# Attention on one Trainium2 core: ten probability buffers and a regrouped last batch, and values of own heads only

## The diff under test

In the first attention the list of probability buffers shrinks from twelve to ten; the third and fourth of the copies that held projected queries and keys are no longer among them, and a wait for their transfer goes. In the last batch the t scores use six PSUM banks instead of three (the nat banks are free by then), and the eight halves of a group's four heads are issued in one turn, first halves of all heads, then second halves; the half that used to be left for the next turn is issued with its own group.

In the second attention a strip's value matmul uses only the weight columns of that strip's four heads, 32 columns instead of 128. A batch's eight blocks then fit in 256 columns of the bank, so there is one value product and one VectorE product per batch; VectorE reads each value four times by broadcast and multiplies by a mask of 128 x 4. The loop's order changes too: the output product moves one step later and stands right behind the scores, and VectorE does the softmax ahead of the gate, and the normalisation ahead of the statistics.

```diff
-        prob = [r.take(512) for _ in range(8)] + [qk_c[side][c] for c in range(2) for side in range(2)]
+        prob = [r.take(512) for _ in range(8)] + [qk_c[side][0] for side in range(2)]
...
+        LAST = 16 * (NB - 1)
+        LAST_BANK = [T_BANK[1], NAT_BANK[2], NAT_BANK[0], T_BANK[2], T_BANK[0], NAT_BANK[1]]
+
+        def t_bank(fill):
+            return T_BANK[fill % 3] if fill < LAST else LAST_BANK[(fill - LAST) % 6]
+
         def t_unit(pe, group, r_, kt):
 
             b, gi = divmod(group, 4)
             g = GROUPS[gi]
             at = SEQ * (b % 2)
-            return pe.matmul(T_BANK[(4 * group + r_) % 3][:, kt * SEQ:(kt + 1) * SEQ],
+            return pe.matmul(t_bank(4 * group + r_)[:, kt * SEQ:(kt + 1) * SEQ],
...
             fill = 4 * group + r_
-            if fill >= 3:
+            if fill in (LAST + 1, LAST + 2, LAST + 5):
+                pe.wait_ge(s["nat_read"], {1: 16 * NB - 2, 2: 16 * NB - 1, 5: 16 * NB}[fill - LAST])
+            elif fill >= LAST + 6:
+                pe.wait_ge(s["exp"], fill - 5)
+            elif fill >= LAST:
+                pe.wait_ge(s["exp"], {0: LAST - 2, 3: LAST - 1, 4: LAST}[fill - LAST])
+            elif fill >= 3:
...
             nat = group + 4
             more = nat < 4 * NB
-            if group:
+            if 0 < group <= 4 * (NB - 1):
                 t_half(pe, group - 1, 3, 1)
-                if nat - 1 < 4 * NB:
-                    nat_half(pe, nat - 1, 3, 1)
-            if group == 4 * NB:
+                nat_half(pe, nat - 1, 3, 1)
+            if not more:
+                for half_ in range(2):
+                    for r_ in range(4):
+                        t_half(pe, group, r_, half_)
                 return
             t_half(pe, group, 0, 0)
-            if more:
-                nat_half(pe, nat, 0, 0)
+            nat_half(pe, nat, 0, 0)
             t_half(pe, group, 0, 1)
-            if more:
-                nat_half(pe, nat, 0, 1)
+            nat_half(pe, nat, 0, 1)
             t_half(pe, group, 1, 0)
-            if more:
-                nat_half(pe, nat, 1, 0)
+            nat_half(pe, nat, 1, 0)
...
         def pe_scores_2(pe, group):
             nat = group + 4
-            more = nat < 4 * NB
+            if nat >= 4 * NB:
+                return
...
-                               v[:, TPB * b + kt, 4 * hf + r_, :], prob[(4 * group + r_) % 12][:, kt * SEQ:(kt + 1) * SEQ],
+                               v[:, TPB * b + kt, 4 * hf + r_, :], prob[(4 * group + r_) % 10][:, kt * SEQ:(kt + 1) * SEQ],
...
-            pe_scores_1(pe, 4 * NB)
...
-            if fill == 10:
-                act.wait_ge(s["loaded"][3], 16 * 8)
             act.wait_ge(s["t_mm"], fill + 1)
-            if group >= 3:
-                act.wait_ge(s["pv"], group - 2)
-            act.activation(prob[fill % 12], T_BANK[fill % 3], ACT.Exp, scale=SCALE).then_inc(s["exp"], 1)
+            if fill >= 10:
+                act.wait_ge(s["pv"], (fill - 10) // 4 + 1)
+            act.activation(prob[fill % 10], t_bank(fill), ACT.Exp, scale=SCALE).then_inc(s["exp"], 1)
...
-                    pe.wait_ge(m["v_exp"], 4 * c)
+                    pe.wait_ge(m["v_exp"], 2 * c)
...
-            def values(t):
-                if t % 4 == 0:
-                    pe.wait_ge(m["k_exp"], 4 * (t // 4) + 4)
+            def values(b):
+                if b % 2 == 0:
+                    pe.wait_ge(m["k_exp"], 4 * (b // 2) + 4)
                 else:
-                    pe.wait_ge(m["v_exp"], t)
-                for i in range(BPT):
-                    at = t * P + i * BLK
+                    pe.wait_ge(m["v_exp"], b)
+                for i in range(NBLK):
+                    at = b * SEQ + i * BLK
                     for a in range(4):
-                        mm = pe.matmul(B_KV[32 * a:32 * a + 32, i * P:(i + 1) * P], h_sel[:, at:at + BLK],
-                                       wattn[1][:, 2, :], start=True, stop=True)
+                        mm = pe.matmul(B_KV[32 * a:32 * a + 32, i * 32:(i + 1) * 32], h_sel[:, at:at + BLK],
+                                       wv_by[:, :, a, :], start=True, stop=True)
                 mm.then_inc(m["v_mm"], 1)
+
+            wv_by = wattn[1][:, 2, :].rearrange("p (r h d) -> p r h d", r=4, h=4)
...
-                pe.wait_ge(m["v_exp"], 2 * b + 2)
+                pe.wait_ge(m["v_exp"], b + 1)
...
             keys(0)
             values(0)
-            values(1)
-            for s in range(NB + 2):
+            for s in range(NB + 3):
                 if s < NB:
                     scores(s)
+                if 0 <= s - 3 < NB:
+                    project(s - 3)
                 if 0 <= s - 1 < NB:
                     prob_T(s - 1)
                 if s + 1 < NB:
-                    values(2 * s + 2)
+                    values(s + 1)
                 if 0 <= s - 2 < NB:
                     out_T(s - 2)
                 if 0 <= s - 1 < NB:
                     weighted(s - 1)
-                if s + 1 < NB:
-                    values(2 * s + 3)
-                if 0 <= s - 2 < NB:
-                    project(s - 2)
...
-            def values(t):
-                dve.wait_ge(m["v_mm"], t + 1)
-                dst = vexp[:, t * BPT:(t + 1) * BPT, :].rearrange("p n (h c) -> p n h c", c=DH + 1)[:, :, :, 0:DH]
-                dve.tensor_tensor(dst, B_KV.rearrange("p (n h d) -> p n h d", n=BPT, d=DH),
-                                  vmask.rearrange("p (h d) -> p h d", d=DH).unsqueeze(1).to_broadcast([P, BPT, H, DH]),
-                                  ALU.mult).then_inc(m["v_exp"], 1)
+            def values(b):
+                dve.wait_ge(m["v_mm"], b + 1)
+                shape = [P, NBLK * 4, 4, DH]
+                dst = vexp[:, b * NBLK:(b + 1) * NBLK, :].rearrange("p n (r h c) -> p (n r) h c", r=4, h=4)[:, :, :, 0:DH]
+                src = B_KV[:, 0:NBLK * 32].rearrange("p (n d) -> p n d", d=DH)
+                dve.tensor_tensor(dst, src.unsqueeze(2).to_broadcast(shape),
+                                  vmask4.unsqueeze(1).unsqueeze(3).to_broadcast(shape), ALU.mult).then_inc(m["v_exp"], 1)
...
             values(0)
-            values(1)
             for s in range(NB + 4):
+                if s < NB:
+                    softmax(s)
                 if 0 <= s - 3 < NB:
                     gate(s - 3)
-                if s < NB:
-                    softmax(s)
                 if s + 1 < NB:
-                    values(2 * s + 2)
+                    values(s + 1)
+                if 0 <= s - 1 < NB:
+                    normalise(s - 1)
                 if 0 <= s - 4 < NB:
                     next_stats(s - 4)
-                if 0 <= s - 1 < NB:
-                    normalise(s - 1)
-                if s + 1 < NB:
-                    values(2 * s + 3)
 
         def pool_blocks(pool):
             m = blk
```

More of the change, by code:

```diff
@@ L186, in build @@
         kmask, vmask4 = r.take(4), r.take(4)
-        vmask = r.take(P)
         b_max, b_den = ([r.take(32) for _ in range(2)] for _ in range(2))
@@ L802, in pe_scores_1 @@
             more = nat < 4 * NB
-            if group:
+            if 0 < group <= 4 * (NB - 1):
                 t_half(pe, group - 1, 3, 1)
-                if nat - 1 < 4 * NB:
-                    nat_half(pe, nat - 1, 3, 1)
-            if group == 4 * NB:
+                nat_half(pe, nat - 1, 3, 1)
[3 more added lines that the diff above has]
+                        t_half(pe, group, r_, half_)
                 return
             t_half(pe, group, 0, 0)
-            if more:
-                nat_half(pe, nat, 0, 0)
+            nat_half(pe, nat, 0, 0)
             t_half(pe, group, 0, 1)
-            if more:
-                nat_half(pe, nat, 0, 1)
+            nat_half(pe, nat, 0, 1)
             t_half(pe, group, 1, 0)
-            if more:
-                nat_half(pe, nat, 1, 0)
+            nat_half(pe, nat, 1, 0)
         def pe_scores_2(pe, group):
             nat = group + 4
-            more = nat < 4 * NB
+            if nat >= 4 * NB:
+                return
             t_half(pe, group, 1, 1)
-            if more:
-                nat_half(pe, nat, 1, 1)
+            nat_half(pe, nat, 1, 1)
             t_half(pe, group, 2, 0)
-            if more:
-                nat_half(pe, nat, 2, 0)
+            nat_half(pe, nat, 2, 0)
             t_half(pe, group, 2, 1)
-            if more:
-                nat_half(pe, nat, 2, 1)
+            nat_half(pe, nat, 2, 1)
             t_half(pe, group, 3, 0)
-            if more:
-                nat_half(pe, nat, 3, 0)
+            nat_half(pe, nat, 3, 0)
         def pe_values(pe, group, kt):
@@ L1489, in pool_blocks_constants @@
             pool.wait_ge(m["consts"], 6)
-            pool.tensor_copy(vmask.rearrange("p (r h d) -> p r h d", r=4, h=4),
-                             vmask4.unsqueeze(1).unsqueeze(3).to_broadcast([P, 4, 4, DH])).then_inc(m["consts"], 1)
```

(18 more changed lines are left out.)

## The program it belongs to

```python
# first layer's attention, for each head
energy = einsum('bhsd,bhtd->bhst', q, k) * scale
out = einsum('bhst,bhtd->bhsd', softmax(energy), v)
y = out.transpose(0, 2, 1, 3).reshape(B, S, D) @ Wo.T + bo
...
# second layer's attention: one key block of 32 per query block (k == 1)
_, idx = top_k(avg_sc, k)
Ksel, Vsel = Kb[:, :, idx], Vb[:, :, idx]
P = softmax(einsum('bhtqd,bhtknd->bhtqkn', Qb, Ksel) * scale)
O = einsum('bhtqs,bhtsd->bhtqd', P, Vsel) @ W_O
```

## Baseline

| what | value |
|---|---|
| median of 3 runs | 495.5 us (494.38 to 496.91) |
| the profiled execution | 494.56 us, its span 492.8 us |
| mean granted TensorE clock | 0.888 of full speed |
| PE / DVE / ACT / POOL busy, whole span | 391.7 / 296.4 / 224.3 / 162.9 us |
| 150 to 175 us (end of first attention): PE busy, granted clock | 25.00 of 25 us, 1.00 |
| 175 to 200 us: PE busy, granted clock | 21.99 of 25 us, 0.95 |
| 200 to 225 us: PE busy, granted clock | 23.82 of 25 us, 0.84 |
| 360 to 380 us (second attention): PE busy, granted clock | 18.05 of 20 us, 1.00 |
| 380 to 400 us (its end): PE busy, granted clock | 13.94 of 20 us, 0.89 |
| 400 to 420 us (behind it): PE busy, granted clock | 9.25 of 20 us, 0.51 |
| exponential of a fill in the first attention (line 1019, 128x512) | 594 ns each, 128 of them |
| row maximum of a score batch in the second attention (line 1660, 128x1024) | 1224 ns each, 8 of them |
| subtraction of it (line 1664, 128x1024) | 1224 ns each, 8 of them |
| copy of the transposed probabilities (line 1624, 128x1024) | 1028 ns each, 8 of them |

### Its profile

One profiled execution on the slowest core, in us unless ns is written; L12 is line 12 of the kernel. 1 busy time (PEld: TensorE's weight loads), 2 busy tenths in 40 slices (PEclk: granted clock), 3 DMA queues, 4 the chain that ended last, 5 costly groups with the idle time before them and its releaser, 6 DMA issues.

```text
span 492.8 us, 10895 instructions
## 1 busy us (share of the span) xinstructions
PE 391.7 (79%) x4184; PEld 245.3 (50%) x4184; DVE 296.4 (60%) x680; ACT 224.3 (46%) x455; POOL 162.9 (33%) x227
## 2 busy tenths in 40 slices
PE   3787979999999997999899972474999626657775
PEld 2453635555555554765556662133666523345545
DVE  6554637777778325368745557444677632778751
ACT  4412536666666653441133352323554415576541
POOL 4720000153245436027347772200011132354622
PEclk9977679999999999699999998559899955999975
DMA  5423201120221293001223102000000000000000
GB/s 155 58 29 49 38 9 53 50 53 3 73 72 51 55 325 100 0 12 48 70 80 91 48 2 85 0 1 1 5 4 4 3 2 0 0 11 12 21 23 21
DMA packets 21689, 21.14 MB, mean 43 GB/s; under 512 B 2983, under 2 KB 16043, under 8 KB 21640
## 3 DMA queue, kind: packets, MB, share of 16 engines
q1 hardware_dynamic: 20136, 18.35, 14.8%
q0 software_dynamic: 1504, 2.12, 1.3%
HBM read 12.80 MB, written 6.27 MB: 39 GB/s over the span
## 4 chain that ended last, share of the span: by engine, by line
PE 59%; DVE 17%; ACT 9%; issue 6%; DMA 4%; POOL 2%; SPq 2%; DVEq 0%; ACTq 0%; POOLq 0%
PE ps L758 10%; PE ps L845 7%; PE ps L749 7%; PE ps L1354 4%; PE ps L1217 3%; DMA arena<-arena 2%; PE ps L1519 2%; PE ps L1890 2%; SPq L408 2%; PE ps L1369 2%; PE ps L1228 2%; PE ps L1910 2%; DVE arena L1269 2%; PE ps L1533 1%; PE ps L1502 1%
## 5 line engine op out<-in xcount | busy, mean ns | idle before, releaser
L944 DVE TENSOR_REDUCE arena<-ps 128x2 f32<-128x512 f32 x128 | 82.9, 687 | 45.0 <-PE ps L749 44.4
L1019 ACT ACTIVATE arena<-ps 128x512 f32<-128x512 f32 x128 | 70.0, 594 | 48.5 <-PE ps L758 44.7
L749 PE MATMUL ps<-arena 32*128 32x256 f32 x512 | 84.0, 434 | 3.7 <-DMA arena<-arena 1.9
L758 PE MATMUL ps<-arena 32*128 32x256 f32 x512 | 79.5, 424 | 3.5 <-ACT arena L1019 2.6
L758 PEld LDWEIGHTS ps<-arena 32*128 32x128 f32 x512 | 48.7, 196 | 27.1 <-issue 22.6
L749 PEld LDWEIGHTS ps<-arena 32*128 32x128 f32 x512 | 53.2, 200 | 9.7 <-DVE arena L944 3.4
L845 PE MATMUL ps<-arena 128*9 128x256 f32 (+1 forms) x512 | 41.1, 395 | 0.0
L1182 POOL DMA_INDIRECT routed<-arena x31 | 32.9, 1061 | 21.6 <-DVE arena L1411 12.1
L1716 POOL TENSOR_TENSOR x<-x,arena 128x256 f32<-128x256 f32 x8 | 5.8, 725 | 82.5 <-DVE arena L1683 82.5
L1217 PE MATMUL ps<-hT,weights 128*128 128x512 f32 x64 | 32.8, 646 | 0.0
L1890 PE MATMUL ps<-wmod,arena 128*128 128x352 f32 x64 | 25.9, 557 | 4.4 <-ACT arena L1960 3.6
(11 more groups left out here) (283 smaller groups left out, 803.3 us busy)
## 6 DMA issues: line engine op xcount, KB each, us to landing
arena<-arena SPq DMA_DIRECT2D x34, 64.0 KB
slots<-zeros SPq DMA_DIRECT2D x8, 258.0 KB, 8.9
arena<-slots SPq DMA_DIRECT2D x16, 129.0 KB, 2.2
bc<-mod_rows SPq DMA_DIRECT2D x8, 256.0 KB, 3.1
weights<-in_wgu SPq DMA_DIRECT2D x8, 256.0 KB, 3.8
x<-in_x SPq DMA_DIRECT2D x4, 256.0 KB, 4.8
weights<-in_wdn SPq DMA_DIRECT2D x2, 512.0 KB, 8.1
arena<-routed SPq DMA_DIRECT2D x4, 256.0 KB, 3.5
```

Of the source, the lines that this page charges most:

```text
L749: return pe.matmul(NAT_BANK[(4 * group + j) % 3][:, qt * SEQ:(qt + 1) * SEQ], qp[32 * r_:32 * r_ + 32, b // 2, g, at + qt * P:at + (qt + 1 ...
L758: return pe.matmul(T_BANK[(4 * group + r_) % 3][:, kt * SEQ:(kt + 1) * SEQ], kp[32 * r_:32 * r_ + 32, b // 2, g, at + kt * P:at + (kt + 1) ...
L944: dve.tensor_reduce(by_head[:, :, NAT_ROWS[j], g2], NAT_BANK[fill % 3].rearrange("p (t k) -> p t k", t=TPB), AX_X, ALU.max).then_inc(s["na ...
L1019: act.activation(prob[fill % 12], T_BANK[fill % 3], ACT.Exp, scale=SCALE).then_inc(s["exp"], 1)
```

## Measured

The edit saved 4.2% of the run time.

The kernel after takes 475.75 us (median of 4 runs, 472.39 to 480.26) against 495.05 us (4 runs of before). The ratio is 0.9582, with a 95% interval from 0.9505 to 0.9659, which is 17 to 24.5 us less. One of the four runs after, 480.26 us, counts as a slow one; the ratio and its interval leave it out.

A forecast was written before the change was run, and what follows sets the result against it. TensorE was taken to bound both places. Saving 4 us in the first attention's last batch and 8 plus 2 us in the second attention, with nothing for ten buffers, gave 482 us, 14 below the median, between 477 and 488.

The forecast's parts named there:

- 4 us from the last batch of the first attention: First attention, last batch: scores over four strips and six banks save 4 us; the earlier row transfer could return up to 1.
- 10 us from the second attention: Second attention: seven shorter intervals between batches save 8 us, and its start another 2 us.
- ten probability buffers should cost nothing: First attention: fewer probability buffers cost nothing, as the value product they wait for already precedes the scores on TensorE.
- The part on TensorE: First attention, last batch: eight half-score matmuls over four strips and six banks take about 1.1 us instead of 2.1.
- ScalarE would then set the pace: First attention, last batch: four exponentials of 594 ns bound each group, about 2.4 us against 3.2, plus small copies.
- The start: Second attention, its start: saves 2 us besides the seven intervals.
- The interval: Second attention, time per batch: falls from 6.75 us to 5.6 us, saving 8 us over seven intervals.
- the narrow values: Second attention, TensorE's value matmuls: half as many with a quarter of the columns, about 3.2 us instead of 17.3.
- the price per record: Second attention, value matmuls: each costs near the 36-column row, 12.5 ns.
- the round trip between the two value halves goes: Second attention, each batch: the round trip between the two value halves disappears; no separate size given.
- The strongest way to a slower kernel: Second attention: shorter matmuls halve TensorE's clock, 4.7 us per batch becomes 9.4, time about 510 us; chance of slower 0.04.

## Review

### Why the prediction was right or wrong

The direction was right and the size was not. Forecast were 14 us: 4 us from the last batch of the first attention, 10 us from the second attention, nothing from the ten buffers. Measured were 19.3 us by the medians. Between the two profiled executions the second attention gave 8.4 us, the first attention ahead of its last batch 6.0 us, the last batch 3.5 us.

The step that failed is the one on the buffers: "ten probability buffers should cost nothing". It asked what the smaller count could cost and not what the removed buffers had cost. They were the staging copies of the fourth chunk of queries and keys, and with them went ScalarE's wait for the eight transfers that read that chunk. This wait was the main cause of the surplus. In the kernel before, the eleventh exponential stood 3.77 us for the transfers, TensorE ran dry behind it for 2.6 us, and its granted clock was then 0.50 from 65 to 70 us. From the first exponential to shortly before the last batch the kernel took 109.45 us; with ten buffers alone it took 103.50 us, and with the whole change 103.46 us. With that one wait put back into the changed kernel, ten buffers kept, the stretch took 109.62 us and the whole 483.96 us instead of 475.75 us. So about 6 us come from there. In three other kernels with the wait the stretch took 108.3 us; there the clock behind the wait was low for about half as long (a mean of 0.83 over the ten microseconds from the eleventh exponential, against 0.67 before). So the wait's price is 4.8 to 6.2 us. By the whole times the effect is larger, 9.9 us for the buffers alone (interval 6 to 12.5) and 8.2 us for the wait put back; the difference lies in stretches that the edits don't touch, and its cause stays open.

After the change, TensorE alone still waits for these transfers, ahead of the first scores that use them, and from 76 to 160 us it shows no wait at all. The Trainium skill, page "DMA: Bandwidth & Descriptors", section "Rules for kernel authors", says to issue a DMA early and wait on its semaphore late. The trace agrees: the early wait on ScalarE had 3.77 us of idle time, the late one on TensorE has none.

The last batch was forecast at 4 us and gave 3.5 us: 22.04 us became 18.56 us, and the last batch alone took 491.07 us against 494.62 us. The part on TensorE held: eight half-scores over four strips took 1.08 us, where two turns of four over three strips took 1.06 us each. In both cases the fullest strip has two half-scores, which would explain the equal times; no run tests that alone. The Trainium skill, page "TensorEngine Tiling (Array Packing)", section "Key Properties", says that tiles operate independently and can execute in parallel. The trace agrees, with those two numbers. That ScalarE would then set the pace did not hold: in the 13.73 us of the last batch after, ScalarE's waits for TensorE add up to 4.3 us, TensorE's for ScalarE to only 0.7 us.

The second attention was forecast at 10 us and gave 8.4 us in its stretch (66.64 to 58.23 us), 9.0 us by the median with this part alone. The start was sized rightly: 2 us forecast, and the first row maximum came 4.48 us after the first key copy instead of 6.55 us. The interval was mis-sized: forecast were 5.6 us per batch, measured 6.00 us (starts of the first and last row maximum, 41.98 us over seven intervals, against 47.64 us before). One term of it was plainly wrong: the narrow values were counted as half as many matmuls, 3.2 us. There are 32 matmuls per batch in both kernels, eight blocks times four strips against two halves of four blocks times four strips; over eight batches they show as 512 records, two for each. Only the columns shrank, and the price per record was right: 512 records took 6.5 us, 12.7 ns each, against 17.3 us before. TensorE kept 3.3 us more than was forecast. That is 0.4 us per batch, as much as the interval missed by, but no run shows that the one makes the other.

That "the round trip between the two value halves goes" was true, but alone it bought little. With narrow values in the old loop order the kernel took 490.5 us against 494.89 us, because TensorE then waited 5.1 us for ScalarE's copy ahead of the output product, against 1.4 us with both. With the new order alone it took 496.45 us, no gain. Both together gave 9.0 us. The narrow values leave TensorE early at the output product; the new order puts the scores, which are ready, ahead of it.

The strongest way to a slower kernel, a lower granted clock in the second attention because its matmuls are shorter, didn't happen. Busy times by window of the kernel after (columns: window and length, PE, PEld, DVE, ACT, POOL busy with counts, granted clock, DMA share, GB/s):

```profile
345.00:355.00 10.00, 7.64 (x347) 6.06 (x345) 8.24 (x10) 5.04 (x7) 1.47 (x2) 1.00 0.02 6
355.00:365.00 10.00, 8.82 (x354) 6.52 (x348) 8.03 (x14) 5.25 (x8) 0.74 (x1) 1.00 0.02 5
365.00:375.00 10.00, 6.88 (x238) 5.40 (x226) 7.50 (x15) 4.63 (x7) 2.19 (x3) 1.00 0.01 3
```

TensorE is busy 69 to 88% of these windows, and the clock stays at 1.00. At the start of the stretch it was lower in both kernels: 0.82 from the first key copy to the second row maximum after, 0.90 before.

The sum by stretches is 6.0 + 3.5 + 8.4 = 17.9 us. The 3.0 us left between the two profiled executions lie between the last copy of attention outputs and the first copy of selected keys (150.59 us before, 147.58 us after); the front took 1.6 us more and the part behind the last gate 1.6 us less. None of this is steady: over the eight kernels profiled, whose edits lie elsewhere, this stretch took 147.6 to 150.8 us, and the whole of what lies outside the three stretches 290.5 to 299.3 us. What the change itself does there isn't settled.

### What to carry to other kernels

When a change removes a buffer, look up what else lived in it and which wait goes with it; a wait on a transfer is found in the view of waits of the engine that does it, and here it was one line, 3.77 us, in a stretch that the forecast left out. Price such a wait by the whole stretch, since TensorE may come out of it at half clock: here 3.8 us of ScalarE's idle time cost 6 us. When one engine's work shrinks, look at what it now meets first: here the narrower values paid in full only with the ready scores moved ahead of the product that had to wait.

### What the runs showed of the hardware that was not expected

The same program on one core differs from one execution to the next by more than some of the effects told here: the kernel after took 472.39 us in one run and 477.71 us in another, at a mean granted clock of 0.903 and 0.890. The clock's share of a difference is seen only when stretches are compared. From the first exponential of the first attention to shortly before its last batch, eight kernels fall into three groups: 103.46 and 103.50 us in two without ScalarE's wait for the transfers, 109.40, 109.45 and 109.62 us in three with it, and 108.26, 108.29 and 108.29 us in three more with it. The last two groups differ in the granted clock behind the wait: over the ten microseconds from the start of the eleventh exponential its mean was 0.66 to 0.68 in the slower three and 0.83 in the faster three, although ScalarE stood still about as long in both: 3.77 to 4.71 us in the slower three, 4.40 to 4.46 us in the faster three.
